# Opening stage of a two-layer attention and expert kernel: scratch laid out by head group, another order of loads and of row scores, half of the values last

**Profile.** One profiled execution on the slowest core, in us unless ns is written; L12 is line 12 of the kernel. 1 busy time (PEld: TensorE's weight loads), 2 busy tenths in 40 slices (PEclk: granted clock), 3 DMA queues, 4 the chain that ended last, 5 costly groups with the idle time before them and its releaser, 6 DMA issues. The chain is left out here.

```text
span 1299.9 us, 19266 instructions
## 1 busy us (share of the span) xinstructions
PE 1158.5 (89%) x7144; PEld 714.0 (55%) x7144; DVE 568.1 (44%) x1587; ACT 452.6 (35%) x584; POOL 205.3 (16%) x334
## 2 busy tenths in 40 slices
PE   5777999999959999999667999999996499999993
PEld 3432333333447888888533223322225499999993
DVE  5465777774263111112356676666505311111112
ACT  4344666666412111121033455555662011111110
POOL 4362222223100000000013000000200111111110
PEclk9998999999959999999878899999997699999997
DMA  7527222200273334445069022220003699998943
GB/s 222 135 106 174 37 38 37 38 1 1 98 260 49 130 129 138 179 176 137 24 225 173 1 37 38 38 38 1 1 2 131 219 369 313 316 319 317 313 150 106
DMA packets 95878, 169.45 MB, mean 130 GB/s; under 512 B 8529, under 2 KB 65569, under 8 KB 94770
## 3 DMA queue, kind: packets, MB, share of 16 engines
q1 hardware_dynamic: 89570, 157.59, 40.5%
q0 software_dynamic: 2208, 6.03, 1.6%
q10 hardware_dynamic: 4016, 4.72, 1.1%
HBM read 148.34 MB, written 19.79 MB: 129 GB/s over the span
## 5 line engine op out<-in xcount | busy, mean ns | idle before, releaser
L1042 ACT ACTIVATE prob<-st_ps 128x1024 f32<-128x1024 f32 x256 | 261.0, 1025 | 192.9 <-PE st_ps L938 107.7
L131 DVE CUSTOM_DVE_ANT_0 junk<-s_ps,bias_rows,mx 128x512 f32<-128x512 f32 x236 | 172.2, 750 | 72.7 <-PE s_ps L116 72.5
L116 PE MATMUL s_ps<-k_stack,q_stack 97*128 97x512 bf16 x468 | 181.3, 392 | 12.6 <-DMA q_stack<-q_scr 6.6
L930 PE MATMUL st_ps<-q_stack,k_stack 100*128 100x512 bf16 x512 | 185.5, 386 | 6.9 <-ACTq L1021 6.9
L131 DVE CUSTOM_DVE_ANT_0 junk<-s_ps,bias_rows 128x512 f32<-128x512 f32 x232 | 156.2, 690 | 75.9 <-PE s_ps L116 72.7
L1429 PE MATMUL h_ps<-expert_in,w 128*128 (+1 forms) x704 | 155.0, 382 | 2.3 <-PEq L64 2.3
L1429 PEld LDWEIGHTS h_ps<-expert_in,w 128*128 128x128 f32 (+1 forms) x704 | 132.7, 189 | 23.0 <-issue 2.5
L950 PE MATMUL o_ps<-prob,v_unit 128*32 128x512 f32 x1024 | 140.6, 603 | 0.5 <-ACT prob L1042 0.5
L116 PEld LDWEIGHTS s_ps<-k_stack,q_stack 97*128 97x128 bf16 x468 | 45.0, 98 | 166.4 <-DVE mx L131 136.6
L1832 ACT ACTIVATE silu<-gu_ps 128x512 f32<-128x512 f32 x46 | 27.5, 597 | 226.7 <-PE gu_ps L1788 226.7
L935 PE MATMUL st_ps<-bias_hi,ident_bf 128*128 128x512 bf16 x256 | 97.9, 382 | 0.0
(11 more groups left out here) (270 smaller groups left out, 1121.7 us busy)
## 6 DMA issues: line engine op xcount, KB each, us to landing
wg<-in_gateT SPq DMA_DIRECT2D x23, 1024.0 KB
wu<-in_upT SPq DMA_DIRECT2D x23, 1024.0 KB
wd<-in_downT SPq DMA_DIRECT2D x23, 1024.0 KB
w<-in_w SPq DMA_DIRECT2D x16, 1368.0 KB
k_stack<-k_scr SPq DMA_DIRECT2D x96, 128.0 KB, 4.9
w<-in_w SPq DMA_DIRECT2D x8, 1280.0 KB
k_scr<-k_parts SPq DMA_DIRECT2D x24, 256.0 KB, 2.5
q_stack<-q_scr SPq DMA_DIRECT2D x96, 64.0 KB, 4.9
```

The costliest lines, as they stand in the source:

```text
L116: pe.matmul(self.ps[:, j % 2], stack(self.pr.Q[b], MROW, i % 2, h, slice(qt * P, (qt + 1) * P)), stack(self.pr.K[b], MROW, i % 2, h, slice ...
L131: self.pr.nc.vector.tensor_tensor_reduce(out=self.junk[:, j % 2], in0=self.ps[:, j % 2], in1=self.m.bias_rows[:, qt, half * 512:(half + 1) ...
L930: pe.matmul(st_ps[:, h], stack(K[b], ROWS, i % 2, h, slice(kt * P, (kt + 1) * P)), stack(Q[b], ROWS, i % 2, h, slice(0, SQ)), start=True, ...
L1042: nc.scalar.activation(prob[:, kt % 2, 2 * hp:2 * hp + 2], st_ps[:, 2 * hp:2 * hp + 2], ACT.Exp).then_inc(exp_done, 1)
```

**Timings so far.**

| what | value |
|---|---|
| median of 3 runs | 1301.94 us |
| the profiled execution's own time | 1301.66 us |
| its span in the trace | 1299.9 us |
| TensorE matmul busy | 1158.5 us (89%) |
| VectorE busy | 568.1 us (44%) |
| ScalarE busy | 452.6 us (35%) |
| GpSimd busy | 205.3 us (16%) |
| mean granted TensorE clock | 0.943 |

**Task.**

```python
x = x + attention0(layernorm(x), ctx, ctx, mask)           # 16 heads, masked keys
x = x + experts_with_capacity(layernorm(x))                # top 2 of 8
x = x + attention1(layernorm(x), ctx, ctx, attn_mask, pad) # additive mask
x = x + experts_top2(x)
# inside an attention
Q, K, V = query @ Wq.T + bq, key @ Wk.T + bk, value @ Wv.T + bv
scores = Q @ K.T / 4 + mask        # per head
out = softmax(scores) @ V
return out @ Wo.T + bo
```

**Modification.**

- The scratch of keys and queries is laid out by head group, with the part as the outer index, so that the three parts of a group lie together. A stack is loaded by three transfers for keys and three for queries in place of six and six; one source part is read several times by a broadcast. A store covers one group (64 rows of a part) in place of two, so there are twice as many.
- Loads: the second half of x goes behind the query weights; value weights, masks and the weights of layer 1's keys come after the constant rows and wait for the second quarter of the context. The constants are made before the query weights are scaled.
- The first query cell is third in place of fourth, and its transposes go ahead of the second key cell. 24 transposes run at the start on the identity.
- A round is half a cell, one score, the other half, the other scores. The second eight values come after the last round.

```diff
-K_PARTS = (0, 1, 0, 2, 0, 1)
-Q_PARTS = (0, 0, 1, 0, 2, 1)
+K_ROWS = ((0, 3, 0), (3, 2, 1), (5, 1, 2))
+Q_ROWS = ((0, 3), (3, 2), (5, 1))
...
-N_DMA = 12
+N_DMA = 6
...
-        cells = [("k", 0, 0, 0), ("k", 0, 0, 1), ("k", 0, 0, 2), ("q", 0, 0, 0), ("k", 0, 0, 3), ("q", 0, 0, 1)]
+        cells = [("k", 0, 0, 0), ("k", 0, 0, 1), ("q", 0, 0, 0), ("k", 0, 0, 2), ("k", 0, 0, 3), ("q", 0, 0, 1)]
...
+                tokens(0)
                 sp.dma_start(wq[:], t["wqT0"].rearrange("(t p) n -> p t n", p=P)).then_inc(wq_in, 16)
                 sp.dma_start(bq[:], t["bq0"]).then_inc(wq_in, 16)
-                sp.dma_start(wv[:], t["wvT0"].rearrange("(t p) n -> p t n", p=P)).then_inc(wv_in, 16)
...
+                tokens(1)
                 sp.wait_ge(const_done, 2)
...
+                sp.wait_ge(ctx_in[1], 16)
+                sp.dma_start(wv[:], t["wvT0"].rearrange("(t p) n -> p t n", p=P)).then_inc(wv_in, 16)
+                sp.dma_start(bv[:], t["bv0"].partition_broadcast(P)).then_inc(wv_in, 16)
+                sp.dma_start(mrow[:], t["mask"].rearrange("(t p) k -> p t k", p=P)).then_inc(m_in, 16)
+                sp.dma_start(mcol[:], t["maskT"].rearrange("(t p) k -> p t k", p=P)).then_inc(m_in, 16)
+                sp.dma_start(wk[:, 1], t["wkT1"].rearrange("(t p) n -> p t n", p=P)).then_inc(wk_in[1], 16)
...
-                keys_out(0, 0, 0, 1)
+                k_out_of(0, 0, 0, 1)
+                q_out_of(0, 0, 2)
                 sp.wait_ge(k_out[0][0][0], 48)
                 k_stack(pr, sp, 0, 0, 0)
-                q_out(0, 0, 3)
-                keys_out(0, 0, 1, 4)
-                sp.wait_ge(m.q_out[0], 48)
+                sp.wait_ge(m.q_out[0][0], 48)
                 q_stack(pr, sp, 0, 0, 0)
...
-                pe.wait_ge(id_done, 3)
+                pe.wait_ge(id_done, 1)
+                for n in range(24):
+                    pe.transpose(kq_ps[:, 2, 0:P], pr.ident[:], pr.ident[:])
                 cell(0)
+                turn(0)
                 cell(1)
-                turn(0)
                 cell(2)
+                turn(1)
                 cell(3)
-                turn(1)
...
-                pe.wait_ge(const_in, 16 * 2 * B)
-                pe.wait_ge(pr.load[0][0], 16 * N_DMA)
                 for r in range(NC - NA):
-                    cell(NA + r)
-                    if r < NV // 2:
-                        value(NV // 2 + r)
-                    if (1, 0) in jobs_of(r):
+                    jobs = jobs_of(r)
+                    cell(NA + r, (0,))
+                    if r == 0:
+                        pe.wait_ge(const_in, 16 * 2 * B)
+                        pe.wait_ge(pr.load[0][0], 16 * N_DMA)
+                    if (1, 0) in jobs:
                         pe.wait_ge(pr.load[0][1], 16 * N_DMA)
-                    row.scores(pe, jobs_of(r))
+                    row.scores(pe, jobs[:1])
+                    cell(NA + r, (1,))
+                    row.scores(pe, jobs[1:])
                     if r == 9:
                         top.turn(pe, 0, 0)
-                top.turn(pe, 0, 1)
+                for n in range(NV // 2, NV):
+                    value(n)
+                    if n == NV // 2 + 2:
+                        top.turn(pe, 0, 1)
...
+def scratch(pr, name, l, i, b, n):
+
+
+    size = 3 * DH * HG * n
+    flat = pr.t[name][l].rearrange("p d k -> (p d k)")
+    return flat[bass.ds((i * B + b) * size, size)].rearrange("(p d h k) -> p d h k", p=3, d=DH, h=HG)
...
+    src = scratch(pr, "k_scr", l, i, b, SK).rearrange("p d h k -> p d (h k)")
+    for r, n, part in K_ROWS:
+        sp.dma_start(pr.K[b][r * DH:(r + n) * DH, bass.ds(i % 2, 1)].rearrange("r o h k -> r (o h k)"),
+                     src[part].unsqueeze(0).broadcast_to([n, DH, HG * SK])).then_inc(pr.load[l][b], 16)
...
+    src = scratch(pr, "q_scr", l, i, b, SQ).rearrange("p d h k -> (p d) (h k)")
+    for r, n in Q_ROWS:
+        sp.dma_start(pr.Q[b][r * DH:(r + n) * DH, bass.ds(i % 2, 1)].rearrange("r o h k -> r (o h k)"),
+                     src[0:n * DH]).then_inc(pr.load[l][b], 16)
...
+def keys_out(pr, sp, l, parts, done, i, b):
+
+    dst = scratch(pr, "k_scr", l, i, b, SK)
+    at = i % 2 * HG * DH
+    for p in range(3):
+        sp.dma_start(dst[p].rearrange("d h k -> h d k"),
+                     parts[at:at + HG * DH, p, i // 2, b * SK:(b + 1) * SK]).then_inc(done[i][b], 16)
```

More of the change, by code:

```diff
@@ L250, in opening @@
         v_ready, v_done = pr.sem("v_ready"), pr.sem("v_done")
-        k_out = [[[pr.sem(f"k_out{l}{dt}{b}") for b in range(B)] for dt in range(DT)] for l in range(2)]
-        cells = [("k", 0, 0, 0), ("k", 0, 0, 1), ("k", 0, 0, 2), ("q", 0, 0, 0), ("k", 0, 0, 3), ("q", 0, 0, 1)]
+        k_out = [[[pr.sem(f"k_out{l}{i}{b}") for b in range(B)] for i in range(NG)] for l in range(2)]
+        cells = [("k", 0, 0, 0), ("k", 0, 0, 1), ("q", 0, 0, 0), ("k", 0, 0, 2), ("k", 0, 0, 3), ("q", 0, 0, 1)]
         cells += [("k", 0, 1, ch) for ch in range(4)] + [("q", 0, 1, 0), ("q", 0, 1, 1)]
@@ L278, in _, with tokens @@
             def _(sp):
-                for i in range(2):
+                def tokens(i):
                     sp.dma_start(pr.x[:, i * NT // 2:(i + 1) * NT // 2],
@@ L282, in _ @@
                                  ).then_inc(x_in[i], 16)
+                tokens(0)
                 sp.dma_start(wq[:], t["wqT0"].rearrange("(t p) n -> p t n", p=P)).then_inc(wq_in, 16)
                 sp.dma_start(bq[:], t["bq0"]).then_inc(wq_in, 16)
-                sp.dma_start(wv[:], t["wvT0"].rearrange("(t p) n -> p t n", p=P)).then_inc(wv_in, 16)
-                sp.dma_start(bv[:], t["bv0"].partition_broadcast(P)).then_inc(wv_in, 16)
-                sp.dma_start(mrow[:], t["mask"].rearrange("(t p) k -> p t k", p=P)).then_inc(m_in, 16)
-                sp.dma_start(mcol[:], t["maskT"].rearrange("(t p) k -> p t k", p=P)).then_inc(m_in, 16)
+                tokens(1)
                 sp.wait_ge(const_done, 2)
@@ L294, in _ @@
                                  const[1:2, 0:SQ].unsqueeze(1).broadcast_to([1, 2 * HG, SQ])).then_inc(const_in, 16)
+                sp.wait_ge(ctx_in[1], 16)
[4 more added lines that the diff above has]
+                sp.dma_start(wk[:, 1], t["wkT1"].rearrange("(t p) n -> p t n", p=P)).then_inc(wk_in[1], 16)
+                sp.dma_start(bk[:, 1], t["bk1"]).then_inc(wk_in[1], 16)
                 def split_done(n):
@@ L299, in split_done, with k_out_of @@
                     sp.wait_ge(lo_done, n + 1)
-                def keys_out(l, dt, b, last):
+                def k_out_of(l, i, b, last):
                     split_done(last)
[L303 to L307, removed]
+                    keys_out(pr, sp, l, k_parts, k_out[l], i, b)
@@ L308, in q_out, with q_out_of @@
+                def q_out_of(i, b, last):
                     split_done(last)
-                    queries_out(pr, sp, 0, m, dt, b)
-                keys_out(0, 0, 0, 1)
+                    queries_out(pr, sp, 0, m, i, b)
+                k_out_of(0, 0, 0, 1)
+                q_out_of(0, 0, 2)
                 sp.wait_ge(k_out[0][0][0], 48)
                 k_stack(pr, sp, 0, 0, 0)
-                q_out(0, 0, 3)
-                keys_out(0, 0, 1, 4)
-                sp.wait_ge(m.q_out[0], 48)
+                sp.wait_ge(m.q_out[0][0], 48)
@@ L317, in _ @@
                 q_stack(pr, sp, 0, 0, 0)
-                q_out(0, 1, 5)
+                k_out_of(0, 0, 1, 4)
+                q_out_of(0, 1, 5)
                 sp.wait_ge(k_out[0][0][1], 48)
                 k_stack(pr, sp, 0, 0, 1)
-                sp.wait_ge(m.q_out[1], 48)
+                sp.wait_ge(m.q_out[0][1], 48)
                 q_stack(pr, sp, 0, 0, 1)
[L323 to L326, removed]
+                for b in range(B):
+                    k_out_of(0, 1, b, 2 + 2 * b)
+                    q_out_of(1, b, 5)
@@ L327, in _ @@
+                for b in range(B):
+                    for i in (2, 3):
+                        k_out_of(0, i, b, 7 + 2 * b)
+                for b in range(B):
+                    for i in (2, 3):
+                        q_out_of(i, b, 10 + b)
                 for dt in range(DT):
                     for b in range(B):
[L329 to L333, removed]
@@ L334, in _ @@
-                for n in range(DT * B):
-                    sp.wait_ge(m.q_out[n], 48)
+                        for i in (2 * dt, 2 * dt + 1):
+                            k_out_of(1, i, b, 12 + 4 * dt + 2 * b + 1)
+                for i in range(NG):
+                    for b in range(B):
+                        for l in range(2):
+                            sp.wait_ge(k_out[l][i][b], 48)
+                        sp.wait_ge(m.q_out[i][b], 48)
             @block.gpsimd
@@ L340, in _ @@
                 identities(pr, pool, id_zero, id_done)
+                g.memset(const[:], 1.0).then_inc(const_done, 1)
+                pool.wait_ge(const_done, 1)
+                g.memset(const[0:1], 0.0).then_inc(const_done, 1)
```

(84 more changed lines are left out.)

**Effect.** Slower: a run takes 3.0% more time than it did.

The changed kernel takes 1341.23 us (median of 4 runs, 1340.92 to 1342.17) against 1302.31 us for the kernel before: a ratio of 1.0301, 95% interval 1.0283 to 1.0318, slower by 3%. The profiled execution has a span of 1339.8 us, 39.9 more than before.

| stretch of the span | before | after | difference |
|---|---|---|---|
| opening, to the first st_ps matmul | 104.4 us | 136.3 us | +31.9 |
| attention of layer 0, to its last bias matmul | 237.4 us | 244.4 us | +7.0 |
| all that follows | 958.1 us | 959.1 us | +1.0 |

The account below looks back on a forecast made before the run. The prediction took the opening stage's rounds to be bound by TensorE, the busiest engine, at 2.6 us. Savings of 14 us (rounds and values), 5 (earlier start) and about 2 (layer 1) total 21: 1281 us, range 1273 to 1292.

Parts of the forecast that it names:

- A round falls from 3.33 to about 2.6 us: Opening stage, fourteen rounds: each falls to TensorE's 2.6 us; with eight values 45 us replace 59, 14 us saved.
- The last key stores hide beside the eight values: End of the opening stage: the last key stores run beside the eight values, which take 7 us.
- The stacks land near 28 us and the rounds start at 33.5, 5 us saved: Opening stage: fewer issues, an earlier query cell and lighter loads bring stacks sooner; VectorE then sets the start; 5 us saved.
- Half the transfers make layer 1's first query stack 2 us faster: Layer 1: the half count of transfers may shorten the wait for its first query stack by about 2 us.
- The way to slower: broadcast loads land later, 2.5 us for each of 14 stacks in both layers, 1350 us: Attention stages: waits for later stacks lose 70 us less 21 gained, about 1350 us; chance of slower 0.06.

**Why the prediction was wrong.**

The main cause of the loss: the changed stores write to a destination whose outermost dimension is the 4 heads, and run on 4 of the 16 DMA engines. With no engine computing, from 110 to 134 us, the DMA share was 0.25 and the rate 97 GB/s. Reordering the weight rows so that 64 rows stand outermost, with everything else kept, took the changed kernel from 1341.2 to 1300.8 us. The outermost count sets it: in the kernel with this repair and that of the loads below (1285.2 us), stores of the same bytes to the same scratch with 2 outermost gave a share of 0.13 and 1407.6 us, with 16 outermost 1285.4 us. The Trainium skill states a rule for it in "DMA: Bandwidth & Descriptors", section "Why a DMA increments its semaphore by 16 and not by 1": the number of DMA engines is the largest up to 16 that divides the slowest dimension of both access patterns, dimensions of size 1 left aside. The shares of 0.25 and 0.13 agree with 4 and 2.

The second cause is of the same kind: the key loads read one part three times and another twice with the copies outermost. Cutting them into single copies took the changed kernel to 1319.2 us, and on top of the repaired stores from 1300.8 to 1285.2 us. In the opening stage such a load also took room from the stores: while the first stack loaded, about 1 packet of stores was under way in place of about 4. A window of the attention stage in which only such a stack was loading, in the changed kernel and then before (stretch and length, then busy us and count of PE, PEld, DVE, ACT and POOL, granted clock, DMA share, GB/s):

```profile
214.00:217.00 3.00, 3.00 (x16) 1.13 (x18) 2.22 (x7) 1.64 (x2) 0.00 (x0) 1.00 0.19 57
217.00:220.00 3.00, 3.00 (x19) 1.00 (x11) 2.14 (x7) 1.44 (x2) 0.00 (x0) 1.00 0.14 57
```

```profile
200.00:203.00 3.00, 3.00 (x18) 0.88 (x17) 2.26 (x7) 2.44 (x3) 0.00 (x0) 1.00 1.05 148
203.00:206.00 3.00, 3.00 (x18) 0.92 (x16) 2.70 (x8) 2.10 (x3) 1.69 (x6) 1.00 0.86 133
```

Shares of 0.19 and 0.14, close to 3 and 2 engines of 16, stand where the kernel before used nearly all. From 214 to 220 us 3 packets were under way for 65% of the time and 2 for 32%.

Step by step:

- *A round falls from 3.33 to about 2.6 us.* Right: 2.47 to 2.55 us in the changed kernel where no store was awaited, with TensorE never idle. With stores and loads repaired, the way from the first cell of the rounds to the end of the last value took 45.2 us (38.95 to 84.17), where 45 were forecast in place of 59.
- *The last key stores hide beside the eight values.* This is the step that failed. It put the stores at nothing beyond the 7 us of the values, with no rate for them, although the change gave them a new destination pattern. In the changed kernel they ran until TensorE had stood for 27.65 us behind the values, where it had stood for 6.88 before, and ScalarE had waited 19.0 us in the rounds for its buffers to be stored.
- *The stacks land near 28 us and the rounds start at 33.5, 5 us saved.* Wrong twice. In the changed kernel the first score came at 46.5 us, since the stores ahead of the first stack and the stack itself were slow. With both repaired the first stack was issued only by 29.7 us. No score waited for a stack then, and the rounds still began at 38.95 us against 38.63 before: the second half of x arrives behind the query weights and TensorE waits 4.3 us for normalised tokens. Behind that wait its granted clock was 0.61 from 22.0 to 27.3 us (mostly 1.2 GHz in place of 2.4), so that two key cells took 5.76 us where one takes 1.9 at the full clock. The first six cells end at 29.3 us where they ended at 26.4.
- *Half the transfers make layer 1's first query stack 2 us faster.* Not seen: that wait was 6.6 us before, 7.2 in the changed kernel and 6.4 with both repaired. With the old scratch and the old twelve transfers a stack, and all else as changed, the kernel took 1285.5 us, as fast as with the new layout repaired (1285.2).
- *The way to slower: broadcast loads land later, 2.5 us for each of 14 stacks in both layers, 1350 us.* The mechanism was half of the truth, its place was not: most stacks have time to spare, and the attention of layer 0 lost 7.0 us in all: 4.7 in one wait for its second pair of stacks and, by an estimate from the granted clock of 0.63 in the 4.2 us behind it, 1.6 at the lower clock. What follows layer 0's attention lost 1.0. The rest of the loss arose in the opening stage. That the 1350 us named there lies near the measured 1341.2 is chance.

The sum by the traces: opening +31.9, attention of layer 0 +7.0, the rest +1.0 us. Without the narrow transfers the change is worth about 17 us: 13.7 in the rounds and values, 3.4 in a shorter wait behind them (3.52 in place of 6.88), less 0.3 for the later start. Of the 21 us that were forecast, only the step of the rounds came true; the 3.4 us had no term in the sum.

**What to carry to other kernels.**

Before a layout change is costed by its bytes and its number of transfers, read the outermost dimension of source and destination: with 4, 3 or 2 there, the transfers here had a fraction of the DMA engines, and a DMA share that stays at 4/16 or 2/16 while nothing computes shows it. The rearrangement in the access pattern could here be moved into the order of the weights, which is set before the launch. When one change mixes a layout and an order of work, try each alone: here one lost 56 us and the other gained 17.

**What was not expected of the hardware.**

A DMA engine's rate did not grow when the others stood idle. At pieces of 2 KB, 97 GB/s over 4 engines is 24 each and 51 over 2 is 25 (worked out from the shares and rates above). In a burst of stores of the kernel before, with all 16 busy, 382 GB/s is 24 each (columns as above):

```profile
80.90:82.10 1.20, 1.20 (x11) 0.79 (x11) 1.10 (x4) 0.40 (x1) 1.20 (x2) 1.00 1.02 382
```

A packet of 2 KB took 84 to 85 ns (median) in all three. It took 151 ns in the rounds of the kernel with 64 rows outermost, whose stores fill one piece of the scratch, and 84 with 16 outermost; the kernels took the same time (1285.2 and 1285.4 us), and why the packets differ stays open.

Issuing slowed with the drain. The last 24 stores of keys took SyncE a median of 1.14 us each to issue in the changed kernel, 0.60 with stores and loads repaired, and 2.44 with stores of 2 outermost. So the issue time of a transfer on SyncE's queue is no fixed price when the transfers drain slowly.
